# Output product of an attention-plus-expert layer: five residual buffers for three, rank matmuls one column block later, statistics block by block

**Trace summary.** How to read it: one execution, slowest core, us unless ns; L and a number is a source line. 1 busy time by engine, 2 the same in 40 slices (tenths; PEclk the granted TensorE clock), 3 DMA queues, 4 the chain that set the end, 5 groups by cost and what they waited for, 6 DMA issues and landing times.

```text
span 4505.2 us, 61026 instructions; the slowest of 8 cores (4459.2 to 4505.2 us)
## 1 busy us (share of the span) xinstructions
PE 4106.6 (91%) x24224; PEld 2281.6 (51%) x24224; DVE 1341.3 (30%) x2667; ACT 762.6 (17%) x1278; POOL 532.5 (12%) x599
## 2 busy tenths in 40 slices
PE   6799999988639999999999998588999999999997
PEld 3555555533225555555555554244555555555553
DVE  5555555565411221212212121112121221212212
ACT  4355555532110000000000000000000000000000
POOL 1000000000031111111111111041111111111113
PEclk9899999999859999999999999798999999999999
DMA  7212121166759977777777776379777777777775
GB/s 125 33 34 39 29 34 29 25 145 131 148 111 211 165 136 137 134 135 137 135 137 132 138 134 127 77 161 210 137 138 136 132 135 138 137 134 133 138 137 145
DMA packets 90036, 543.51 MB, mean 121 GB/s; under 512 B 12112, under 2 KB 12496, under 8 KB 36064
## 3 DMA queue, kind: packets, MB, share of 16 engines
q0 software_dynamic: 77040, 493.10, 59.8%
q1 hardware_dynamic: 12720, 46.51, 4.7%
HBM read 941.35 MB, written 47.24 MB: 219 GB/s over the span
## 4 chain that ended last, share of the span: by engine, by line
PE 66%; DMA 4%; issue 1%; POOL 0%; another core or an unknown queue 0%; ACT 0%; DVE 0%; POOLq 0%; DVEq 0%; ACTq 0%; SPq 0%
PE pg L1294 22%; PE py L1319 22%; PE pu L1301 22%; DMA xg<-xln_d,idxt 2%; DMA yac<-x_d,idxt 1%; DMA wsl<-wall,idxw 1%; PE pg L1273 1%; POOL wsl L1119 0%; POOL tabu L1098 0%; ACT xs L1205 0%; DVE yac L1259 0%; POOL out_s L1139 0%; POOLq L1108 0%; POOLq L1118 0%
## 5 line engine op out<-in xcount | busy, mean ns | idle before, releaser
L1294 PE MATMUL pg<-xs,wsl 128*128 128x256 bf16 (+2 forms) x6144 | 1066.8, 327 | 8.7 <-issue 4.6
L1301 PE MATMUL pu<-xs,wsl 128*128 128x256 bf16 (+2 forms) x6144 | 1062.1, 326 | 1.7 <-issue 1.7
L1319 PE MATMUL py<-wsl,hb 128*128 128x512 bf16 x4608 | 1017.8, 384 | 25.8 <-DVE yac L1259 20.3
L1294 PEld LDWEIGHTS pg<-xs,wsl 128*128 128x128 bf16 x6144 | 602.6, 98 | 412.1 <-issue 16.6
L1301 PEld LDWEIGHTS pu<-xs,wsl 128*128 128x128 bf16 x6144 | 600.8, 98 | 400.3 <-issue 3.1
L1249 DVE TENSOR_TENSOR hb<-tmp,pu 128x384 bf16<-128x384 bf16 (+2 forms) x384 | 213.0, 555 | 1805.0 <-PE pu L1301 1772.5
L1319 PEld LDWEIGHTS py<-wsl,hb 128*128 128x128 bf16 x4608 | 455.0, 99 | 581.6 <-issue 52.5
L1119 POOL DMA_INDIRECT wsl<-wall,idxw x384 | 360.1, 938 | 2648.9 <-PE pu L1301 1645.8
L1216 ACT ACTIVATE tmp<-pg 128x384 bf16<-128x384 f32 (+2 forms) x384 | 188.1, 490 | 2711.1 <-PE pg L1294 2669.9
L1259 DVE SCALAR_TENSOR_TENSOR yac<-py,tabu,yac 128x512 f32<-128x512 f32 x576 | 432.1, 751 | 701.1 <-PE py L1319 653.5
L839 PE MATMUL pp<-xb,wq 128*128 128x512 bf16 x1024 | 237.8, 385 | 12.9 <-DVE xb L592 12.9
(11 more groups left out here) (140 smaller groups left out, 1935.6 us busy)
## 6 DMA issues: line engine op xcount, KB each, us to landing
xt<-x_tm SPq DMA_DIRECT2D x16, 768.0 KB, 6.6
x_d<-xt SPq DMA_DIRECT2D x16, 768.0 KB, 12.8
xb<-x_fm POOLq DMA_DIRECT2D x16, 512.0 KB, 48.0
wq<-wqh POOLq DMA_DIRECT2D x16, 512.0 KB, 5.1
wi<-wip POOLq DMA_DIRECT2D x8, 1024.0 KB, 8.0
wf<-wfh POOLq DMA_DIRECT2D x16, 512.0 KB, 6.0
xln_d<-xlt SPq DMA_DIRECT2D x16, 512.0 KB, 10.1
xb<-wod POOLq DMA_DIRECT2D x6, 1024.0 KB, 25.7
```

The source lines that it names most:

```text
L1294: mm = t.matmul(pg[n % 2][:, 0:w * 128], wt[:, k * 128:(k + 1) * 128], xs[:, c0:c0 + w * 128], start=(k == 0), stop=(k == NK - 1))
L1301: mm = t.matmul(pu[n % 2][:, 0:w * 128], wt[:, H + k * 128:H + (k + 1) * 128], xs[:, c0:c0 + w * 128], start=(k == 0), stop=(k == NK - 1))
L1319: mm = t.matmul(py[y % 4][:], hb[:, h0:h0 + 128], wt[:, c * 512:(c + 1) * 512], start=(c == 0), stop=(c == FC - 1))
```

**Starting point.**

| what | value |
|---|---|
| median of 3 runs | 4499.65 us (4495.47 to 4504.68) |
| the profiled execution's own time | 4506.74 us |
| its span, slowest core (core 4) | 4505.2 us |
| spans of the eight cores | 4459.2 to 4505.2 us |
| PE busy over the span | 4106.6 us (91%) |
| PE busy from 1000 to 1050, and 1200 to 1250 us | 48.41 and 28.93 us of 50 |
| blocks 1 to 3: first and last matmul start | 1010.5 and 1241.0 us |

**Reference program.**

```python
x = L0_attn_x                                   # 8 x 2048 x 2048
x = x + attn(layernorm(x))                      # ends in rms_norm(res) @ Wo
x = x + ffn(layernorm(x))

def attn(x):
    ...
    res = o.transpose(1, 0, 2, 3).reshape(b, s, NH * DV)
    res = _rms_norm(res, g_weight)
    return res @ Wo

def ffn(x):
    logits = x @ gate_w.T                       # two experts
    probs = softmax(logits)
    sel = argmax(probs)
    h = silu(x @ w_gate[sel].T) * (x @ w_up[sel].T)
    return (h @ w_down[sel].T) * probs[sel]
```

**Change tried.** The ring of residual buffers has five entries; the two new ones lie where the first quarter of the output weights lay, and are first loaded once its last product is done. A load of tile i+4 is issued behind the stores of tile i, when those of tile i-1 have landed (before: a load of tile i+3, when those of tile i have landed). The rank matmuls of tile i-1 stand behind the third block of tile i, not the second. VectorE takes the statistics of a column block right behind its eviction; the routing weight of tile i-1 (which waits for ScalarE's exponential) is made in tile i. The ring of PSUM banks starts with those that the first columns don't use.

```diff
+NXT = 5
@@ buffers
+                with ExitStack() as wa:
+                    xt34 = [wa.enter_context(nc.sbuf_tensor(f"xt{i + 3}", [128, 1536], F32)) for i in range(2)]
                 wob0 = [Ef(nc.sbuf_tensor(f"wob0{i}", [128, 8 * 512], BF16)) for i in range(2)]
...
-                xt = [Ef(nc.sbuf_tensor(f"xt{i}", [128, 1536], F32)) for i in range(3)]
+                xt = [Ef(nc.sbuf_tensor(f"xt{i}", [128, 1536], F32)) for i in range(3)] + xt34
...
-            pw = [pp[0], pp[1], pp[2], sp, op, hp]
+            pw = [sp, op, hp, pp[0], pp[1], pp[2]]
@@ sync
                 load_x(1)
                 load_x(2)
+                sy.wait_ge(s_pj, n_front + CH)
+                load_x(3)
+                load_x(4)
                 for i in range(CH):
...
-                    if i + 3 < CH:
-                        sy.wait_ge(s_nd, i + 1)
-                        sy.wait_ge(s_xst[i % 3], 32 * (i // 3 + 1))
-                        load_x(i + 3)
+                    if i >= 1 and i - 1 + NXT < CH:
+                        sy.wait_ge(s_nd, i)
+                        sy.wait_ge(s_xst[(i - 1) % NXT], 32 * ((i - 1) // NXT + 1))
+                        load_x(i - 1 + NXT)
@@ vector
+                def weight_of(i):
+                    v.wait_ge(s_ex, i + 1)
+                    v.tensor_scalar(exc[:, i:i + 1], exc[:, i:i + 1], 1.0, None, ALU.add)
+                    v.drain()
+                    v.reciprocal(tokw[:, 2 * i + 1:2 * i + 2], exc[:, i:i + 1])
...
                     for db in range(3):
                         v.wait_ge(s_wm, 3 * i + db + 1)
                         xs_ = x1[:, db * 512:(db + 1) * 512]
                         v.scalar_tensor_tensor(xs_, pw[(3 * i + db) % 6][:], r3t[:, c], xs_,
                                                ALU.mult, ALU.add).then_inc(s_wb, 1)
-                    v.drain()
-                    for db in range(3):
+                        v.drain()
                         v.bn_stats(s6[:, (db + 1) * 6:(db + 2) * 6], x1[:, db * 512:(db + 1) * 512])
...
                     if i >= 1:
+                        weight_of(i - 1)
                         rank_to_row(i - 1)
-                    v.wait_ge(s_ex, i + 1)
-                    v.tensor_scalar(exc[:, c], exc[:, c], 1.0, None, ALU.add)
-                    v.drain()
-                    v.reciprocal(tokw[:, 2 * i + 1:2 * i + 2], exc[:, c])
-                    v.drain()
+                weight_of(CH - 1)
                 rank_to_row(CH - 1)
@@ tensor
-                        if gd == 0:
+                        if gd == 3:
                             t.wait_ge(s_wa, CH)
...
                         mm.then_inc(s_wm, 1)
-                        if db == 2 and i >= 1:
-                            rank(i - 1)
+                    if i >= 1:
+                        rank(i - 1)
                 rank(CH - 1)
```

More of the change, by code:

```diff
@@ L157, in build_program @@
         s_wm = sem("s_wm")
-        s_xt = [sem("s_xt0"), sem("s_xt1"), sem("s_xt2")]
+        s_xt = [sem(f"s_xt{i}") for i in range(NXT)]
         s_bn = sem("s_bn")
@@ L168, in build_program @@
         s_tab = sem("s_tab")
-        s_xst = [sem("s_xst0"), sem("s_xst1"), sem("s_xst2")]
+        s_xst = [sem(f"s_xst{i}") for i in range(NXT)]
         s_xlst = [sem("s_xlst0"), sem("s_xlst1")]
@@ L385, in load_x @@
                 def load_x(i):
-                    sy.dma_start(out=xt[i % 3][:], in_=x_tm[i * 128:(i + 1) * 128, 512:2048]
-                                 ).then_inc(s_xt[i % 3], 16)
+                    sy.dma_start(out=xt[i % NXT][:], in_=x_tm[i * 128:(i + 1) * 128, 512:2048]
+                                 ).then_inc(s_xt[i % NXT], 16)
                 sy.wait_ge(s_pj, mj[NJ - 4] + 1)
@@ L410, in _ @@
                     x1v = x1_d[512 * i:512 * (i + 1), :].rearrange("(p c) d -> p c d", c=4)
-                    sy.dma_start(out=x1v[:, 0, :], in_=x1a(i)).then_inc(s_xst[i % 3], 16)
-                    sy.dma_start(out=x1v[:, 1:4, :], in_=xt[i % 3][:].rearrange("p (c d) -> p c d", c=3)
-                                 ).then_inc(s_xst[i % 3], 16)
-                    if i + 3 < CH:
-                        sy.wait_ge(s_nd, i + 1)
-                        sy.wait_ge(s_xst[i % 3], 32 * (i // 3 + 1))
-                        load_x(i + 3)
-                for j in range(3):
-                    sy.wait_ge(s_xst[j], 32 * len(range(j, CH, 3)))
+                    sy.dma_start(out=x1v[:, 0, :], in_=x1a(i)).then_inc(s_xst[i % NXT], 16)
+                    sy.dma_start(out=x1v[:, 1:4, :], in_=xt[i % NXT][:].rearrange("p (c d) -> p c d", c=3)
+                                 ).then_inc(s_xst[i % NXT], 16)
+                    if i >= 1 and i - 1 + NXT < CH:
+                        sy.wait_ge(s_nd, i)
+                        sy.wait_ge(s_xst[(i - 1) % NXT], 32 * ((i - 1) // NXT + 1))
+                        load_x(i - 1 + NXT)
+                for j in range(NXT):
+                    sy.wait_ge(s_xst[j], 32 * len(range(j, CH, NXT)))
                 for j in range(2):
@@ L566, in _ @@
                                   bias=nbt[:, i:i + 1])
-                    s_.activation(xlt[i % 2][:, 512:2048], xt[i % 3][:], AF.Identity, scale=rlt[:, i:i + 1],
+                    s_.activation(xlt[i % 2][:, 512:2048], xt[i % NXT][:], AF.Identity, scale=rlt[:, i:i + 1],
                                   bias=nbt[:, i:i + 1]).then_inc(s_xl, 1)
@@ L732, in _ @@
                 for i in range(CH):
-                    x1 = xt[i % 3]
+                    x1 = xt[i % NXT]
                     c = slice(i, i + 1)
                     s6 = st6[:, i * 24:(i + 1) * 24]
-                    v.wait_ge(s_xt[i % 3], 16 * (i // 3 + 1))
+                    v.wait_ge(s_xt[i % NXT], 16 * (i // NXT + 1))
                     for db in range(3):
```

**Estimate beforehand.** The prediction took the output product's loop to be bound by residual-buffer turnaround. Between 64 us saved at TensorE's pace and 48 us at the DMA's bound, nearer the latter, it expected 50 us less: 4450 us, range 4436 to 4474.

**Effect.** Change in run time: -0.97%.

| | before | after |
|---|---|---|
| median | 4499.09 us | 4462.45 us |
| ratio, 95% interval | | 0.9903 (0.9878 to 0.9928) |
| span of the slowest core in the profile | 4505.2 us | 4452.4 us |
| spans of the eight cores, mean | 4485.8 us | 4430.1 us |

The ratio is 44 us of the time before; the forecast was 50 us, and the measured median lies in its range.

A forecast was written before the change was run, and what follows sets the result against it.

The forecast's parts named there:

- buffer turnaround: Output product's loop: residual loads wait for the same buffer's store; queue waits 147.8 us, VectorE 57.2 us, TensorE 57.6 us.
- TensorE's pace: Output product's loop: at 3.46 us a block, 16 tiles take 170 us instead of 234, so 64 us go.
- the DMA's bound: Output product's loop: 2.36 MB a tile at some 203 GB/s take 11.6 us, 186 us for 16; 48 us go.
- the later rank matmuls: Output product's loop: moving them gives the rank matmuls one more block of slack, 3.46 us.
- the tail doesn't change: Behind the loop's last tile: the tail and the feed-forward part were to keep their time.
- The rival forecast: Output product's loop: longer stores hold VectorE at normalised rows, loop stays 234 us, about 4503 us; no separate chance, slower overall 0.02.

**Why the prediction was right, and which of its terms was off.**

**The cause was named rightly: buffer turnaround.** The prediction said that a residual could only be loaded when the store of the same buffer had landed, so that VectorE came late and TensorE behind it. The main cause of the measured gain (ratio 0.9903, some 44 us) is the ring of five: with it alone, the rest of the kernel ordered as before, the stretch from the first matmul of the output product to the first transpose of the feed-forward part fell from 285.9 to 238.9 us (mean of the cores), 47 of the 59 us that the whole change took off. With the new order alone and three buffers it fell by only 13 us, VectorE of one core waited 61.7 us for residuals over the loop, where it had waited 57.2 us, and the time stayed where it was (1.0014, 0.9971 to 1.0056).

**TensorE's pace was right, and is reached.** Forecast were 170 us for 16 tiles, from blocks 3.46 us apart plus 0.4 us around the rank matmuls. In the changed kernel the loop of the output product, from its first matmul to its last, took 166.2 to 167.7 us on half of the cores. With two thirds of the residual's columns left out of the loads from tile 5 on, all eight took 166.2 or 166.3 us, 48 times 3.46: the rank matmuls cost nothing between blocks that don't wait for them. A small slip stood beside it: the loop before was put at 234 us, up to 1244.6 us, but its last matmul started at 1241.0 us, so it took 230.5 us on that core, and 222.0 us as the mean.

**The step that missed is the DMA's bound.** The prediction took 11.6 us a tile at 203 GB/s and 186 us for 16 tiles, and leaned to that bound; the loop came in at 166.2 to 174.8 us. The rate was about right: the cores looked at moved 188 and 203 GB/s, and 204 and 215 with more traffic. The bytes were counted for the wrong window. The 16 tiles are 37.7 MB, but inside the loop the cores moved 31.3 to 32.4 MB: three of the 16 loads are issued ahead of it, and the stores of the last tiles land behind it. 32 MB at 203 GB/s are 158 us, which is under TensorE's 166. The bound is near all the same. With a load of 0.52 MB more a tile the loop took 193.3 us (37.2 to 39.5 MB moved in it, at 195 to 204 GB/s by core); with 0.52 MB less it took 166.2 us. So the traffic cost the changed kernel 3.7 us of loop on average.

**The new order was worth more than it was credited with, and the split of it stays open.** The prediction credited the later rank matmuls with 3.46 us of slack and gave VectorE's new order no price. Behind the ring of five the order, with the new start of the PSUM ring, is worth 12 us (238.9 to 226.8 us from the first matmul of the output product to the first transpose). With only the rank matmuls put back early, four cores of one execution lost 6.3 of the 8.3 us that the order was worth on them, and six cores of another 2.9 of 13.9 us. VectorE's chain did get shorter: its wait for ScalarE's exponential, 19.4 us over the loop of one core with the ring alone, is down to 0.9 us, and the statistics behind each eviction bring the aggregate 0.9 us behind the last eviction of a tile instead of 2.0 us (one tile of each kernel looked at), at the price of two more drains a tile. What the start of the PSUM ring gives was not run by itself.

**Why the gain still came near to 50 us.** This was in part luck, as errors met. The prediction took the loop of the slowest core, 234 us, where the mean is 222.0 us, and ended it near 186 us, where the mean is 169.9 us; so its 48 us by the DMA's bound stand beside 52 us measured. Behind the loop 7 us went as well, where "the tail doesn't change" was said, and the feed-forward part took 3 us back (3193.1 to 3196.0 us, mean). The two profiled executions differ by 53 us, the mean of their cores by 56 us, the ratio says 44 (32 to 55): the slowest of the eight cores, which sets the time, is not the same one in every execution, and in the changed kernel cores 0 to 3 had both the longer loops (170.7 to 174.8 us against 166.2 to 167.7) and the longer rest. Why these four had the longer rest is open; in the profile before it was mostly the other die.

The rival forecast, that deeper loads would only lengthen the stores and hold VectorE at the normalised rows, named a real effect: on the slowest core the stores of the sums take 21.4 us to land, and VectorE waits 16.8 us for normalised rows to land, for 1.8 us before on that core. It costs a few us and not the gain. It takes over only with more traffic (36.7 us of waits on that core with the extra load).

The Trainium skill, "Perfetto Trace Analysis", in Identifying the Most-Contended Engine, calls occupancy of the 16 DMA engines misleading and asks for HBM utilization instead. On occupancy the runs agree: the queue of one core was 98.0% busy at 173 GB/s with no wait for it, and 99.8% at 189 GB/s with 15.2 us of waits. The rate alone did not tell either, as another core moved 208 GB/s and lost nothing. The same page's section Optimization Strategy says that the same gap repeated on the engine that should be saturated can mean that there are too few buffers for the next tile. The trace agrees: before, TensorE waited eleven times at the rank matmuls, 57.6 us in 190 us, behind VectorE's ten waits for residuals of up to 12.0 us; after two more buffers VectorE has no such wait.

**What to carry to other kernels.**

Where a buffer is loaded, used and stored, its ring must cover load, work and store together; when the queue's longest wait is for its own stores and the compute engine's for the loads, more buffers are worth more than a new order of the work. When you bound a loop by its traffic, count only the bytes that must move inside it, leave out what a deeper ring loads ahead and what drains behind, and set the sum against the time that the compute engine needs by itself. Test such a bound from both sides, with a little less and a little more traffic.

**What was not expected of the hardware.**

The busy share of the queue was no measure of room. On one core and in one stretch it read 98.0% at 173 GB/s, 99.8% at 189 and 103.7% at 204, while the loop took 166.2, 173.5 and 192.4 us; only VectorE's waits for its stores (none, 15.2 and 36.7 us) told how much room was left. A mixed stream of loads and stores on all eight cores gave 204 GB/s on this core and 215 GB/s on another, when an extra load made such waits the brake.
